# An LSTM by sweeps over all time steps: x and Wx loaded by gate halves on two queues, and work moved between ScalarE, VectorE and TensorE

**Profile.** The page is one execution under the profiler, slowest core; times in us unless marked ns, Lnnn a source line. Parts: engine busy times, 40 slices in busy tenths (PEclk is TensorE's granted clock), DMA queues, the critical chain, the costliest instruction groups (busy, mean ns, idle before and its releaser), DMA issues.

```text
span 119.6 us, 1998 instructions; the slowest of 8 cores (118.2 to 119.6 us)
## 1 busy us (share of the span) xinstructions
PE 87.1 (73%) x658; PEld 63.5 (53%) x658; DVE 99.6 (83%) x250; ACT 88.8 (74%) x220; POOL 4.8 (4%) x32
## 2 busy tenths in 40 slices
PE   5703698748896875999888889886569988898400
PEld 1302355436665554777666667764337866557400
DVE  0650358999999999999999999999999999899610
ACT  4206979566988766999988988888788999998200
POOL 6200240000000000000000000000000000000000
PEclk9999999999999999999999999999967999999975
DMA  2999200000000000000000000000000000001300
GB/s 61 137 284 332 66 0 0 0 3 5 3 0 0 0 0 5 0 0 0 0 0 5 3 0 0 0 0 5 0 3 0 0 0 5 0 0 60 118 5 0
DMA packets 1981, 3.29 MB, mean 28 GB/s; under 512 B 425, under 2 KB 1457, under 8 KB 1970
## 3 DMA queue, kind: packets, MB, share of 16 engines
q1 hardware_dynamic: 1666, 2.10, 6.4%
q10 hardware_dynamic: 304, 1.05, 3.2%
HBM read 2.63 MB, written 0.52 MB: 26 GB/s over the span
## 4 chain that ended last, share of the span: by engine, by line
DVE 51%; ACT 14%; PE 12%; DMA 9%; issue 8%; SPq 1%; DVEq 0%
DVE cell L462 19%; DMA wx<-Wx 9%; DVE product L450 6%; DVE H L478 5%; DVE H_int L474 5%; PE Z L868 5%; PE Z L278 4%; ACT gates L387 4%; DVE delta L503 3%; ACT tanh L408 2%; ACT gates L384 2%; ACT tanh_cell L408 2%; DVE wx_low L515 2%; ACT forget L403 2%; PE Z L345 2%
## 5 line engine op out<-in xcount | busy, mean ns | idle before, releaser
L278 PE MATMUL Z<-delta,wh_round 128*128 128x256 f16 x352 | 47.5, 279 | 15.6 <-DVE delta L490 5.0
L278 PEld LDWEIGHTS Z<-delta,wh_round 128*128 128x128 f16 x352 | 32.4, 99 | 28.2 <-DVE delta L490 8.5
L384 ACT ACTIVATE gates<-Z 128x256 f32<-128x256 f32 (+1 forms) x52 | 19.9, 382 | 4.0 <-PE Z L278 3.8
L408 ACT ACTIVATE tanh<-cell 128x256 f16<-128x256 f32 x24 | 10.0, 416 | 6.9 <-DVE cell L462 6.2
L462 DVE TENSOR_TENSOR_SCAN cell<-gates,cell,product 128x256 f32<-128x256 f16 (+1 forms) x20 | 14.9, 745 | 0.0
L390 ACT ACTIVATE gates<-Z 128x512 f16<-128x512 f32 x24 | 14.3, 597 | 0.7 <-PE Z L868 0.6
L450 DVE TENSOR_TENSOR product<-gates 128x256 f16<-128x256 f16 (+1 forms) x40 | 13.6, 340 | 1.3 <-ACT gates L390 1.2
L462 DVE TENSOR_TENSOR_SCAN cell<-gates,product 128x256 f32<-128x256 f16 (+1 forms) x20 | 13.7, 684 | 0.0
L408 ACT ACTIVATE tanh_cell<-cell 128x256 f32<-128x256 f32 x28 | 11.7, 418 | 2.7 <-DVE cell L462 2.0
L393 ACT ACTIVATE gates<-Z 128x768 f32<-128x768 f32 x16 | 13.0, 814 | 0.0
L474 DVE SCALAR_TENSOR_TENSOR H_int<-gates,tanh 128x256 int16<-128x256 f16 x24 | 10.2, 423 | 0.7
(11 more groups left out here) (93 smaller groups left out, 129.1 us busy)
## 6 DMA issues: line engine op xcount, KB each, us to landing
x_rows<-x SPq DMA_DIRECT2D x2, 256.0 KB, 5.5
wx<-Wx ACTq DMA_DIRECT2D x1, 512.0 KB, 7.3
wx<-Wx SPq DMA_DIRECT2D x1, 512.0 KB, 10.6
wh<-Wh ACTq DMA_DIRECT2D x1, 512.0 KB, 11.1
wh<-Wh SPq DMA_DIRECT2D x1, 512.0 KB, 11.7
out<-y_rows SPq DMA_DIRECT2D x1, 256.0 KB, 3.1
out<-y_rows SPq DMA_DIRECT2D x2, 128.0 KB, 1.8
b_rows<-b ACTq DMA_DIRECT2D x1, 4.0 KB
```

The source lines that it names most:

```text
L278: mm = nc.tensor.matmul(z_of(b, target, g), gate_w(w, k, g, target), moved, start=False, stop=True, skip_group_check=True)
L384: nc.scalar.activation(gate_of(tiles, b, c, G), z_of(b, c, G), ACT.Tanh, scale=DOWN).then_inc(s.gate_done[b][c], 1)
L408: nc.scalar.activation((tanh_16 if cheap else tanh_cell)[c][:, span(b)], cell[c][:, span(b)], ACT.Tanh, scale=0.5 if by_tanh else 1.0).the ...
```

**Old kernel.**

- profiled execution, its own time: 121.41 us
- span of its slowest core: 119.6 us
- busy over the span: VectorE, ScalarE, TensorE: 99.6, 88.8, 87.1 us
- busy from 48 to 84 us: VectorE, ScalarE, TensorE: 35.77, 31.80, 30.75 us
- mean of ScalarE's passes in a turn of the first sweeps: G, I with F, tanh of the cell, O: 382, 597, 416, 368 ns
- TensorE's squares at the end, 32 of them (line 345): 1.84 us
- VectorE's 16-bit h (line 541), each of four: 0.22 us
- the flag is made (line 603): at 114.5 us

**Task.**

```python
# x: (8, 512, 256), h0: (8, 256), Wx and Wh: (256, 1024), b: (1024,), all float32
xW = einsum("ntd,dg->ntg", x, Wx) + b
prev_c = zeros_like(h0)
def step(prev_h, prev_c, xw_t):          # scanned over the 512 time steps
    a = xw_t + prev_h @ Wh
    i, f, o = sigmoid(a[:, :Hd]), sigmoid(a[:, Hd:2*Hd]), sigmoid(a[:, 2*Hd:3*Hd])
    g = tanh(a[:, 3*Hd:])
    next_c = f * prev_c + i * g
    next_h = o * tanh(next_c)
out = x + hs
```

**Change tried.**

- Loads. Before: SyncE's queue has both halves of x, Wx rows 128 to 255, Wh rows 128 to 255, h0 and the bias as one row; ScalarE's queue the bias and the other rows of Wx and Wh. After: each queue has one pair of gates of Wx for all rows (O and G on ScalarE's, I and F on SyncE's), one half of x and one half of Wh. x's second half is issued behind Wx.
- Start. Wx's upper 16-bit part is made by pair of gates in place of channel half; TensorE waits for each pair on its own, and turns the second half of x between the first and the second unit. VectorE fills z of the first two units and half of the fourth, ScalarE the third and the other half.
- Squares of x and Wh (ScalarE) are made in early turns. The 16-bit h of sweep 4 (low_H) moves from VectorE to ScalarE. The second such part (low_change) is taken a sweep earlier.
- In the first six sweeps h of channel half 0 is made behind the scan of channel half 1.
- End. The output is turned with transposes by a plain identity and halved in ScalarE's pass. TensorE makes the squares of the changes, which now cover one sweep more, ahead of the last block's outputs, and those of Wx between these two. VectorE makes both maxima of the errors ahead of the squares.
- The fallback loop adds the bias on VectorE.

```diff
@@ -55,8 +55,10 @@
 LOW_FROM = 4
 LOW_FIRST = [5, 6]
 
-LOW_TO = 9
-LOW_SECOND = [10, 11]
+LOW_TO = 8
+LOW_SECOND = [9, 10]
+
+OG, IF = 1, 0
 
 
 def lstm_residual(nc, x, h0, Wx, Wh, b_in_dram, out):
...
@@ -296,7 +296,8 @@
         for k in range(C):
             for sweeps, made, moved in ((LOW_FIRST, low_H_made, low_H), (LOW_SECOND, low_change_made, low_change)):
                 if m == sweeps[k]:
-                    pe.wait_ge(made[b][k], 1)
+                    for each in range(b + 1):
+                        pe.wait_ge(made[each][k], 1)
                     for target in range(C):
                         pe.wait_ge(main.gate_done[b][target], gates_by(m + 1))
                         pe_products(b, target, wh_low, k, moved[:, k, before(b)], None)
@@ -334,25 +335,30 @@
                                   skip_group_check=True)
         mm.then_inc(sent_summed, 1)
 
-    def pe_squares(pe):
+    def pe_gram(n, first, blocks):
+        for i, each in enumerate(blocks):
+            mm = nc.tensor.matmul(SQUARES_BANK[:, n * P:(n + 1) * P], each, each, start=first and i == 0,
+                                  stop=i == len(blocks) - 1, skip_group_check=True)
+        mm.then_inc(squared, 1)
+
+    def pe_change_squares(pe):
 
         pe.wait_ge(main.gate_done[1][0], gates_by(SWEEPS))
-        late = [[sent(m, c, slice(2 + r * P, 2 + (r + 1) * P)) for c in range(C) for r in range(ROWS)]
-                for m in (SWEEPS - 3, SWEEPS - 2)]
-        wx_blocks = [wx_parts[0][:, k, n * P:(n + 1) * P] for k in range(KD) for n in range(GATES * C)]
-        for n, blocks in enumerate(late + [wx_blocks]):
-            for i, each in enumerate(blocks):
-                mm = nc.tensor.matmul(SQUARES_BANK[:, n * P:(n + 1) * P], each, each, start=n == 0 and i == 0,
-                                      stop=i == len(blocks) - 1, skip_group_check=True)
-        mm.then_inc(squared, 1)
+        for n, sweeps in enumerate((range(LOW_TO + 1, SWEEPS - 2), [SWEEPS - 2])):
+            pe_gram(n, n == 0, [sent(m, c, slice(2 + r * P, 2 + (r + 1) * P)) for m in sweeps for c in range(C)
+                                for r in range(ROWS)])
+
+    def pe_wx_squares(pe):
+
+        pe_gram(2, False, [wx_parts[0][:, k, n * P:(n + 1) * P] for k in range(KD) for n in range(GATES * C)])
 
     def pe_y(pe, s, sweeps, b, c):
         pe.wait_ge(s.gate_done[0][b], gates_by(sweeps) if s is main else 2 * sweeps)
         pe.wait_ge(s.yT_made[b][c], 1)
         for r in range(ROWS_B):
             at = (b * ROWS_B + r) * P
-            mm = nc.tensor.matmul(Y_BANK[b][:, r * HID + c * P:r * HID + (c + 1) * P], yT[c][:, at:at + P],
-                                  half_ident[:, :], start=True, stop=True, skip_group_check=True)
+            mm = nc.tensor.transpose(Y_BANK[b][:, r * HID + c * P:r * HID + (c + 1) * P], yT[c][:, at:at + P],
+                                     ident[:, :])
         mm.then_inc(s.y_summed, 1)
 
     def pe_flag(pe, s):
@@ -426,7 +432,14 @@
         act.wait_ge(s.y_summed, C * (b + 1))
         for r in range(ROWS_B):
             nc.scalar.activation(y_rows[:, b * ROWS_B + r, :], Y_BANK[b][:, r * HID:(r + 1) * HID],
-                                 ACT.Copy).then_inc(s.y_made, 1)
+                                 ACT.Copy, scale=0.5).then_inc(s.y_made, 1)
+
+    def act_low_H(act, b, c):
+
+        t = own(b)
+        act.wait_ge(main.H_made[b][c], LOW_FROM + 1)
+        nc.scalar.activation(low_H[:, c, t], H_int[:, LOW_FROM, c, t], ACT.Copy,
+                             scale=2.0 / H_UP).then_inc(low_H_made[b][c], 1)
 
 
 
@@ -503,15 +516,15 @@
             nc.vector.tensor_tensor(out=sent(m, c, t), in0=H_of(m, c, t), in1=H_of(m - 1, c, t),
                                     op=ALU.subtract).then_inc(done, 1)
 
-    def dve_wx_high(dve, c, k):
-        dve.wait_ge(wx_in[k], 16)
-        columns = [w[:, k, :].rearrange("p (g n) -> p g n", g=GATES)[:, :, c * P:(c + 1) * P] for w in (wx_parts[0], wx)]
-        nc.vector.tensor_scalar(out=columns[0], in0=columns[1], scalar1=PART_UP, scalar2=None,
-                                op0=ALU.mult).then_inc(wx_high_made[c], 1)
+    def dve_wx_high(dve, half, k):
+        dve.wait_ge(wx_in[half][k], 16)
+        columns = slice(half * 2 * HID, (half + 1) * 2 * HID)
+        nc.vector.tensor_scalar(out=wx_parts[0][:, k, columns], in0=wx[:, k, columns], scalar1=PART_UP, scalar2=None,
+                                op0=ALU.mult).then_inc(wx_high_made[half], 1)
 
     def dve_wx_low(dve, k):
-        for c in range(C):
-            dve.wait_ge(wx_high_made[c], KD)
+        for half in range(2):
+            dve.wait_ge(wx_high_made[half], KD)
         nc.vector.scalar_tensor_tensor(out=wx_parts[1][:, k, :], in0=wx[:, k, :], scalar=PART_UP,
                                        in1=wx_parts[0][:, k, :], op0=ALU.mult,
                                        op1=ALU.subtract).then_inc(wx_low_made, 1)
@@ -533,13 +546,6 @@
         dve.wait_ge(wh_half_made, 1)
         nc.vector.scalar_tensor_tensor(out=wh_low[:, k, :], in0=wh[:, k, :], scalar=0.5 * UP, in1=wh_half[:, k, :],
                                        op0=ALU.mult, op1=ALU.subtract).then_inc(wh_low_made, 1)
-
-    def dve_low_H(dve, b, c):
-
-        t = own(b)
-        dve.wait_ge(main.H_made[b][c], LOW_FROM + 1)
-        nc.vector.tensor_scalar(out=low_H[:, c, t], in0=H_int[:, LOW_FROM, c, t], scalar1=2.0 / H_UP, scalar2=None,
-                                op0=ALU.mult).then_inc(low_H_made[b][c], 1)
 
     def dve_low_change(dve, b, c):
         t = own(b)
@@ -570,7 +576,7 @@
                                 apply_absolute_value=True).then_inc(main.worst_found, 1)
 
     def dve_squares(dve):
-        dve.wait_ge(squared, 1)
+        dve.wait_ge(squared, 3)
         nc.vector.tensor_reduce(squares[:, 0:3], SQUARES_BANK[:, 0:3 * P].rearrange("p (n c) -> p n c", n=3), axis=AX.X,
                                 op=ALU.max).then_inc(squares_found, 1)
 
@@ -621,24 +627,27 @@
 
     Y_PIECES = BLOCKS - 1 + ROWS_B
 
-    def load_wx(eng, k):
-        eng.dma_start(wx[:, k, :], Wx[k * P:(k + 1) * P, :]).then_inc(wx_in[k], 16)
+    def load_wx(eng, half, k):
+        columns = slice(half * 2 * HID, (half + 1) * 2 * HID)
+        eng.dma_start(wx[:, k, columns], Wx[k * P:(k + 1) * P, columns]).then_inc(wx_in[half][k], 16)
+
+    def load_x(eng, b):
+        r0 = b * ROWS_B
+        eng.dma_start(x_rows[:, r0:r0 + ROWS_B, :],
+                      x[b * W:(b + 1) * W, :].rearrange("(r p) d -> p r d", p=P)).then_inc(x_in[b], 16)
+
+    def load_wh(eng, k):
+        eng.dma_start(wh[:, k, :], Wh[k * P:(k + 1) * P, :]).then_inc(wh_in[k], 16)
 
     with es, nc.Block() as block:
         @block.sync
         def _(sp):
-            def load_x(b):
-                r0 = b * ROWS_B
-                sp.dma_start(x_rows[:, r0:r0 + ROWS_B, :],
-                             x[b * W:(b + 1) * W, :].rearrange("(r p) d -> p r d", p=P)).then_inc(x_in[b], 16)
-
-            load_x(0)
-            load_x(1)
-            load_wx(sp, 1)
-            sp.dma_start(wh[:, 1, :], Wh[P:2 * P, :]).then_inc(wh_in[1], 16)
+            load_x(sp, 0)
+            for k in range(KD):
+                load_wx(sp, IF, k)
+            load_wh(sp, 0)
             with nc.allow_non_contiguous_dma("the start state as a column"):
                 sp.dma_start(h0T[:, :], h0.rearrange("(k p) -> p k", p=P)).then_inc(h0_in, 16)
-            sp.dma_start(b_flat[:, :], b_in_dram.rearrange("(r n) -> r n", r=1)).then_inc(b_flat_in, 16)
 
             sp_y(sp, main)
 
...
@@ -713,21 +716,17 @@
         @block.scalar
         def _(act):
             act.dma_start(b_rows[:, :], b_in_dram.rearrange("(r n) -> r n", n=P)).then_inc(b_in, 16)
-            load_wx(act, 0)
+            for k in range(KD):
+                load_wx(act, OG, k)
+            load_x(act, 1)
 
             nc.scalar.activation(spare[:, :], nc.const_aps.tensor(0.0, [P, 1], F32), ACT.Sigmoid)
-            act.dma_start(wh[:, 0, :], Wh[0:P, :]).then_inc(wh_in[0], 16)
-            for b in range(BLOCKS):
-                act_x_high(act, b)
-
+            load_wh(act, 1)
+            act_x_high(act, 0)
+            act_xT(act, 0)
             act.wait_ge(bT_copied, 1)
             act.wait_ge(zeros_made, 1)
-            for b, c in UNITS[:2]:
-                act_start_z(act, b, c, [O, G])
-            for b in range(BLOCKS):
-                act_xT(act, b)
-            for b in range(BLOCKS):
-                act_x_squares(act, b)
+            act_start_z(act, *UNITS[2], [G, O, I, F])
 
             turns = [(m, b, c) for m in range(SWEEPS) for b, c in UNITS]
             for now, following in zip([None] + turns, turns + [None]):
@@ -735,7 +734,8 @@
                     m, b, c = following
                     act_gates(act, main, m, b, c, m < CHEAP, m >= BY_TANH)
                 if following == turns[0]:
-                    act_start_z(act, *UNITS[-1], [O, G])
+                    act_x_high(act, 1)
```

(101 more changed lines are left out.)

**After the run.** Change in run time: -4.5%.

The changed kernel took 116.88 us (median of 6 runs, 116.47 to 117.95) against 122.41 us for the kernel before (6 runs, 121.86 to 123.32): a ratio of 0.9554, 95% interval 0.9491 to 0.9616. It is 5.5 us faster; 3.2 us were forecast. The profiled execution took 117.95 us.

The account below looks back on a forecast made before the run. VectorE was taken to bound the sweeps, between a start-up waiting for Wx and an end hanging on squares and flag. Sum: 122.2 - 2.8 + 0.7 - 0.3 - 0.8 = 119.0 us, between 117.0 and 121.0.

Parts of the forecast that it names:

- all that lies behind the flag: From the flag to the end of the span: the sum had no term; the last output was said to end near the flag.
- The start: Loads and first products: less of Wx needed for the first unit, VectorE's third product and the time about 2.8 us earlier.
- The sweeps: Turns: ScalarE's added passes and squares cost 0.7 us; VectorE's saved passes and the later h bring at most 0.3.
- The forecast's way to a slower kernel: Wx no earlier, x's second half holding TensorE, ScalarE's passes stretching eight turns by 0.4 us each: 124.5 us; slower 0.03.
- The end ahead of the flag: After the sweeps: second maximum over the errors, 0.68 us, moves ahead of the squares; 0.8 us taken off.

**Why the prediction was wrong.**

The direction was right, the size was not: 119.0 us were forecast, with 117.0 as the lower end of the range, and 116.88 us were measured against 122.41 for the kernel before. The main cause is a part that the forecast left out: the time behind the flag, in which TensorE branches over the fallback loop, fell by 3.4 us of the 5.5.

**The step that failed: all that lies behind the flag was taken as fixed.** The forecast's sum had no term for the time between the flag and the end of the span. The prediction's reading was that nothing of the fallback is executed. This was true and did not make it free. That part fell from 4.6-5.1 us to 1.65-1.73 us on every core: with only the new fallback loop put in the kernel before, the time fell from 122.02 to 118.63 us, and with only 64 instructions put back in the changed kernel's fallback it rose from 116.88 to 119.50 us. Taking just TensorE's 16 bias matmuls out of the old fallback, with the load of the bias row and its waits kept, gave 118.92 us; this isolates TensorE's program from everything else that the fallback's change touched. The traces show the wait itself. TensorE's branch over the loop took 3.27 to 3.82 us on the cores of the kernel before and 0.34 to 0.35 in the changed one; it took 3.33 to 3.84 in the two kernels with 64 instructions more, and 0.35 in the two with the shorter loop in the kernel before. Some 0.9 to 1.3 us into each long branch a 16 KB packet begins on the queue that carries TensorE's instructions. Where the branch is short, the next such packet begins only when branch and span have ended. On core 2 of the kernel before the packet was there some 1.4 us before the branch ended; what the rest waits for is not shown.

Without this part the forecast was too high and not too low. Up to the flag core 2 gained 1.99 us, where 3.2 were forecast, and the kernel before with the new fallback alone and the changed kernel are 1.75 us apart (118.63 and 116.88). That the total lies only 0.1 us outside the range is luck: a gain that was left out and a gain that was put too high stood against each other.

It is a matter of place and not of length. With 64 instructions added far ahead, in the idle time of the start, and the fallback left short, the gap was back at 4.7-5.2 us and the time at 119.50 us. The branch's target then lay as far into TensorE's program as in the kernel before: both kernels have 658 matmuls ahead of the branch, the changed loop is about 64 instructions shorter, and 64 were added. How the place is counted, and at which instruction the step lies, stays open: the runs have it at the place of before and not 64 instructions sooner. The Trainium skill (Runtime: NRT & Kernel Launch, Instruction fetch mechanics) says that an engine's instructions come in blocks of 16 KiB, 256 of them. The same section of the Trainium skill says that a taken branch whose target is outside the two blocks at hand has to wait until a DMA has fetched it. The traces agree: a transfer of about 16 KB lies within the branch where it takes 3.3 to 3.8 us and none where it takes 0.35, and the step is between two targets that are 64 instructions apart.

**The start: right in kind, and twice too large.** Expected was the third product of VectorE (its i*g for the third unit) 2.8 us earlier, and as much off the time. On core 2 the first product came 2.67 us earlier (16.55 to 13.88) and the third 1.37 (19.92 to 18.55); over all cores it came 0.3 to 2.3 us earlier. The last piece of Wx did land sooner, on core 2 9.0 us after its issue in place of 10.6. The prediction said that x's second half comes behind Wx, but gave this no price of its own. From the first to the third product core 2 needed 3.37 us before and 4.67 after. The transposes of that half, two copies, and the clear and fill of the fourth unit's z now stand behind the first unit. With x's second half issued ahead of Wx the same stretch took 4.58 us, so it is not the landing that costs these 1.3 us; that it is the order of the work is read from the timeline, and no run put the order back. On the two cores of the changed kernel where TensorE waited for x's second half (0.78 and 0.91 us) the stretch was 6.4 and 6.5 us. With x's second half ahead of Wx the kernel took 118.91 us, 2 us more than the changed one; on core 2 the O and G gates of Wx took 1.4 us longer to land and the third product came 1.29 us later, and the rest of the 2 us is open. With the old order of the loads the changed kernel took 117.58 us, 0.7 us more, which the intervals do not tell from nothing.

**The sweeps: a net loss of 0.4 us was forecast, and 0.7 were lost.** From the fourth scan to the last, core 2 took 84.29 us before (22.98 to 107.27) and 85.01 after (21.27 to 106.28): 0.7 us lost. 0.3 of it lie between the fourth scan and the fifth, where the second sweep begins. 0.4 lie in the sixth sweep, where ScalarE now makes the 16-bit h: scan to scan it took 6.36 us before and 6.74 after. The windows of core 2 (columns: TensorE, its weight loads, VectorE, ScalarE, GpSimd, clock, DMA), before and then after, show that the bound changed hands:

```profile
52.00:60.00 8.00, 7.06 (x62) 5.72 (x62) 8.00 (x25) 7.56 (x21) 0.00 (x0) 1.00 0.00 0
```

```profile
52.00:60.00 8.00, 7.14 (x63) 5.55 (x61) 7.68 (x20) 8.00 (x24) 0.00 (x0) 1.00 0.00 0
```

VectorE was full and has room now; ScalarE had room and is full. ScalarE's four passes for the 16-bit h, 0.41 to 0.49 us each, cost more than VectorE's four of 0.22 us had; no run put them back, so this rests on the windows and the sixth sweep. The forecast's way to a slower kernel had eight turns stretched by 0.4 us each; in the sixth sweep four turns together took 0.4 us more, and Wx landed sooner, so it did not come. What the later h of channel half 0 is worth was not tried; scans of the first sweeps now come in pairs (1.10 us apart at 47.18 and 48.28), but a whole sweep takes as long as before: the fifth 6.16 us before and 6.11 after. Taking the second 16-bit part one sweep earlier moved its 0.9 us from the tenth sweep to the ninth and hardly changed the sum: sweeps nine to twelve took 27.85 us before and 27.73 after.

Three cores lost more. On cores 0, 6 and 7 of the changed kernel the fourth scan to the last took 86.1 to 86.2 us, 1.2 more than on core 2. It lies in the fourth and fifth sweeps, where TensorE's granted clock was 0.57 to 0.72 from 44 to 48 us; on core 2 it was 1.00. Core 7 is the slowest core of the profile. The change did not bring this: cores 0 and 7 of the kernel before with the new fallback alone had a clock of 0.57 to 0.58 in the same stretch and lost 0.9 us in the fifth sweep.

**The end ahead of the flag: right.** Expected were 0.8 us less from moving the second maximum ahead of the squares; the time from the last scan to the flag fell from 7.23 to 6.23 us. Before, VectorE waited 0.90 us for TensorE's squares; now this maximum stands in that place. TensorE's eight more squares did not show, since on core 7 they were done at 111.50 us, while VectorE was at the two maxima of the errors until 112.75.

**What to carry to other kernels.**

Code that is never run still has a place in an engine's instruction program. Where a kernel ends on a branch over a loop, look at the time between the last useful instruction and the end of the span, at how long each engine's branch took, and for a late packet on the instruction queue. If the branch is long, a program that is shorter anywhere ahead of the branch's target may save microseconds. The gain is a step, here of 3.4 us at 64 instructions, and what lies beyond the step was not tried. When a cost is moved out of a full engine, add the receiving engine's busy time over the same stretch first. And an earlier first piece is worth only what the chain from the first to the last piece leaves of it.

**What was not expected of the hardware.**

TensorE's branch over a loop that was not entered took 3.3 to 3.8 us or 0.35, according to where its target lay in the program, with the same work executed. In the kernels where it was long the instruction queue has 6 packets up to the end of the span, in the others 5.

Two loads of 256 KB of x, each ahead of Wx on its queue, did not land alike: 2.6 to 3.4 us after issue on SyncE's queue and 5.8 to 7.2 on ScalarE's over the eight cores, in the kernel with x's second half ahead of Wx. Behind 512 KB of Wx it took 9.0 to 10.8 us.
